# A third score buffer in PSUM for the attention stage, with the context accumulator moved into the transpose buffer

### Which function is being tuned?

```python
scores = jnp.einsum('bhid,bhjd->bhij', q, k) + _alibi_mask(s, NUM_HEADS)[None]
attn = jax.nn.softmax(scores, axis=-1)
ctx = jnp.einsum('bhij,bhjd->bhid', attn, v)
...
x = x + _layernorm(_L0_attn_ref(_layernorm(x, axis=-1), ...), axis=-1)
x = x + _layernorm(_L0_ffn_ref(_layernorm(x, axis=-1), ...), axis=-1)
```

### What was edited?

A third score buffer `psC` is taken, and the phases rotate over three buffers; TensorE begins phase n when ScalarE is done with phase n-3. The bank of 512 f32 columns that `psctx` had is given up: `psctx` becomes a view of the second half of `pspt`, whose first 512 bf16 columns are the odd one of the two transpose buffers. So TensorE waits, ahead of the first transposes into that half, until the context before has been copied out.

```diff
+        psC = ctx.enter_context(nc.psum_tensor("b_psC", [128, 1024], F32))
         pspt = ctx.enter_context(nc.psum_tensor("b_pspt", [128, 2048], BF16))
-        psctx = ctx.enter_context(nc.psum_tensor("b_psctx", [128, 512], F32))
-        psS = [psA, psB]
+        psS = [psA, psB, psC]
+        psctx = pspt.bitcast(F32)[:, 512:1024]
...
-                        ps = psS[pc % 2]
-                        if pc >= 2:
-                            t.wait_ge(sex, pc - 1)
+                        ps = psS[pc % 3]
+                        if pc >= 3:
+                            t.wait_ge(sex, pc - 2)
...
                     if tg >= 2:
                         t.wait_ge(ptv, tg - 1)
+                    if tk == 1 and gs >= 1:
+                        t.wait_ge(ce, gs)
...
-                        ps = psS[pc % 2]
+                        ps = psS[pc % 3]
```

### What did one profiled run look like?

One profiled execution on the slowest core, in us unless ns is written; L12 is line 12 of the kernel. 1 busy time (PEld: TensorE's weight loads), 2 busy tenths in 40 slices (PEclk: granted clock), 3 DMA queues, 4 the chain that ended last, 5 costly groups with the idle time before them and its releaser, 6 DMA issues. The chain is left out here.

```text
span 9322.3 us, 82576 instructions; the slowest of 8 cores (9232.6 to 9322.3 us)
## 1 busy us (share of the span) xinstructions
PE 7007.7 (75%) x30208; PEld 2765.0 (30%) x30208; DVE 2638.2 (28%) x5232; ACT 1678.5 (18%) x2574; POOL 730.2 (8%) x1231
## 2 busy tenths in 40 slices
PE   0096385757777777777777756999699979997997
PEld 0042132322222222222222222333233423342333
DVE  4200000002555555555555533110111011101101
ACT  6211010102222222222222224000100010001001
POOL 0000000000000000000000000013200410140023
PEclk9998697977555555555655577999899989998998
DMA  7912702151000000000000055553555455455544
GB/s 226 202 39 59 123 29 54 44 110 60 15 15 15 26 14 15 14 15 26 15 15 14 4 182 158 121 132 95 149 127 118 117 150 131 97 142 131 127 104 127
DMA packets 686308, 781.93 MB, mean 84 GB/s; under 512 B 235062, under 2 KB 636534, under 8 KB 659128
## 3 DMA queue, kind: packets, MB, share of 16 engines
q0 software_dynamic: 421216, 470.06, 20.6%
q1 hardware_dynamic: 264696, 306.59, 12.0%
HBM read 407.41 MB, written 117.44 MB: 56 GB/s over the span
## 5 line engine op out<-in xcount | busy, mean ns | idle before, releaser
L931 PE MATMUL d_pgu<-d_ha,d_wd 128*128 128x512 bf16 x4096 | 954.9, 399 | 21.3 <-DMA d_wd<-down_u 21.1
L892 PE MATMUL d_pgu<-d_l,d_wg 128*128 128x512 bf16 x4096 | 935.1, 382 | 0.0
L903 PE MATMUL d_pgu<-d_l,d_wu 128*128 128x512 bf16 x4096 | 928.6, 380 | 0.0
L418 PE MATMUL b_pspt<-b_id,b_pb 128*128 128x128 bf16 x5120 | 640.4, 297 | 188.5 <-DVE b_ptb L525 166.4
L1021 DVE TENSOR_SCALAR d_ua<-d_pgu,d_su 128x512 bf16<-128x512 f32 x256 | 192.1, 750 | 1788.5 <-PE d_pgu L903 1788.5
L234 PE MATMUL A2K_pa<-A2K_X,A2K_W 128*128 128x512 bf16 x1024 | 228.4, 385 | 565.9 <-DMA A2K_X<-ln1x_s 565.9
L234 PE MATMUL A2V_pa<-A2V_X,A2V_W 128*128 128x512 bf16 x2048 | 469.5, 392 | 241.5 <-DMA A2V_X<-ln1x_s 241.5
L387 PE MATMUL b_psA<-b_al,b_on 2*128 2x512 bf16 x640 | 295.4, 557 | 420.9 <-ACT b_pb L560 392.4
L831 POOL DMA_DIRECT2D d_wd<-down_u x1024 | 542.9, 572 | 779.8 <-PE d_pgu L931 758.3
L525 DVE COPY b_ptb<-b_pspt 128x512 bf16<-128x512 bf16 x1280 | 533.9, 423 | 242.9 <-PE b_pspt L418 238.4
L931 PEld LDWEIGHTS d_pgu<-d_ha,d_wd 128*128 128x128 bf16 x4096 | 413.5, 102 | 563.4 <-issue 188.7
(11 more groups left out here) (151 smaller groups left out, 5355.6 us busy)
## 6 DMA issues: line engine op xcount, KB each, us to landing
d_wg<-gate_u POOLq DMA_DIRECT2D x64, 2048.0 KB, 10.1
d_wu<-up_u POOLq DMA_DIRECT2D x64, 2048.0 KB, 15.0
d_wd<-down_u POOLq DMA_DIRECT2D x1024, 128.0 KB, 2.3
a_xt<-x_seq SPq DMA_DIRECT2D x32, 1024.0 KB, 6.7
ln1x_s<-a_lnx SPq DMA_DIRECT2D x32, 512.0 KB, 7.8
a_xt<-x_own SPq DMA_DIRECT2D x16, 1024.0 KB, 6.6
A2K_Wf<-qkv_w POOLq DMA_DIRECT2D x16, 1024.0 KB, 11.5
k_s<-A2K_st SPq DMA_DIRECT2D x32, 512.0 KB, 2.6
```

The source lines that it names most:

```text
L418: ins = t.transpose(pspt[:, (tg % 2) * 1024 + r_ * 128: (tg % 2) * 1024 + (r_ + 1) * 128], PB[:, pb0 + r_ * S + tk * 128: pb0 + r_ * S + ( ...
L892: ins = t.matmul(psG, WG[:, (sxg % 2) * 8192 + hh * 512 + i * 128: (sxg % 2) * 8192 + hh * 512 + (i + 1) * 128], L3T[:, hh * 512:(hh + 1) ...
L903: ins = t.matmul(psU, WU[:, (sxg % 2) * 8192 + hh * 512 + i * 128: (sxg % 2) * 8192 + hh * 512 + (i + 1) * 128], L3T[:, hh * 512:(hh + 1) ...
L931: ins = t.matmul(psD[:, hm * 512:(hm + 1) * 512], WD[:, ((idg % 2) * 8 + ii) * 512 + hm * 128: ((idg % 2) * 8 + ii) * 512 + (hm + 1) * 128 ...
```

### What were the times without the change?

| | us |
|---|---|
| time, median of 2 (lowest to highest) | 9573.64 (9545.78 to 9601.49) |
| the profiled execution, its own time | 9323.89 |
| its span, slowest core | 9322.3 |
| spans of the 8 cores | 9232.6 to 9322.3 |
| attention stage, first to last score matmul or transpose | about 2225 to 5365 |
| PE busy | 7007.7 (75%) |
| DVE busy | 2638.2 (28%) |
| ACT busy | 1678.5 (18%) |

### Faster or slower?

The kernel now needs 4.4% less time.

| | before | with the change |
|---|---|---|
| time, median (lowest to highest) | 9589.10 us, 10 runs (9303.28 to 10105.15) | 9191.32 us, 11 runs (8878.98 to 9426.17) |
| ratio, 95% interval | | 0.956 (0.9518 to 0.9602) |
| span of the profiled execution | 9322.3 us | 8906.2 us |
| attention stage, slowest core | 3150.1 us | 2743.3 us |
| PE busy | 7007.7 us | 6804.7 us |

What follows compares the result with a forecast made beforehand. The score phases were taken as a ring over two buffers, paced mostly by TensorE at half clock. Savings of 265 us from waits and slack plus 70 us from the clock, 335 us off 9573.64, gave 9240 us, range 9000 to 9375.

Steps and rivals of the forecast that it cites:

- 265 us by waits and slack: Attention score phases: fewer TensorE waits for ScalarE and one earlier fill save about 16.5 us per head, 265 us for 16 heads.
- 70 us by the clock: Score phases: dense phases may win full clock back, a fill falling to about 1.1 us; up to 200 us, about 70 counted.
- TensorE sets most of the pace, at half clock, and waits 0.8 us in about every second phase: Score phases: unmasked fill about 1.95 us, wait 0.81 us; removed waits save 5, 2.5, 1 us in 16-, 12-, 8-phase slots.
- One more phase is filled inside the wait at a slot's start: Slot start: the 7.78 us wait stays, but one more phase filled inside it takes 1.95 us off what follows.
- The new wait for the context is free: Ahead of the transposes: costs nothing, since VectorE copies the context out before starting the next slot's maxima.
- A slot of 8 phases loses some 3 us: 8-phase score slots: some 3 us saved each, including 1 us of waits for ScalarE and an earlier fill.
- The 6.8 us without a gap at half clock: Score phases before the change: TensorE stayed at half clock through 6.8 us without a gap, so only about 70 us was counted.
- The other side: Slot tail: clock stays half and TensorE arrives sooner only to wait for VectorE, halving the gain, 9440 us; no chance given.
- the ring of fill, maximum and exponential: Score phases: TensorE's fill, VectorE's maximum (1.22 us) and ScalarE's exponential (1.11 us) cycle over two buffers; a third adds slack.

Runs made afterwards that it cites:

- run 28: Not a run label: words from "run 28 us without a gap", said of 16-phase slots with the change, which took 0.956 of the time before.

### Why was the prediction right, and which term was too small?

I had forecast a ratio of 0.965 (9240 of 9573.64 us), and 0.956 (0.9518 to 0.9602) was measured; the median of all runs was 9191.32 us, inside the range of 9000 to 9375 us. The forecast was made of 265 us by waits and slack, which came as forecast, and of 70 us by the clock, which came about twice as large, in other slots and by another mechanism than I had in mind. That the second term helped the sum is luck.

(A slot is four query tiles of 128 rows, a phase one tile against 1024 keys, and a fill the matmuls that write the scores of a phase, with the ALiBi bias, into a buffer. The mask is added in the last phase of a tile.) The main cause is the third score buffer, in two ways. It lets TensorE run through the score phases without waiting for ScalarE, and in the slots of 8 phases TensorE thereby keeps the full clock that it has from the product with V before them. With two buffers and only the context accumulator moved, the kernel took 9297.41 and 9304.02 us against 9273.97 us before, so the move of the accumulator gave nothing. With the third buffer the waits of TensorE's ALiBi matmuls for ScalarE fell from 515.0 us in 257 waits to 277.0 us in 63, the attention stage from 3150.1 to 2743.3 us, and an 8-phase slot from 19.6 to 11.2 us.

- *TensorE sets most of the pace, at half clock, and waits 0.8 us in about every second phase; the third buffer takes these waits away.* Right. I had 5.0 us for a slot of 16 phases and 2.5 us for one of 12. With three buffers but without the fill ahead at a slot's start these slots went from 46.0 to 40.8 and from 35.9 to 33.3 us, 5.2 and 2.6 us.
- *One more phase is filled inside the wait at a slot's start, worth 1.95 us.* Right, in place and size: between the kernel without that fill and the whole change lie 2.2 us in a slot of 16 phases and 2.4 in one of 12. With the whole change the slots of 16, 12 and 4 phases lost 7.5, 5.0 and 1.9 us, where I had 7, 4.5 and 2. That is 14.4 us per head, 230 of the 407 us, and I had 216.
- *The new wait for the context is free.* Right to 0.3%, as the kernel with the accumulator moved alone shows.
- *A slot of 8 phases loses some 3 us, and of the clock I count about 70 us.* This is the term that was too small. I looked for the clock in dense phases that win it back, of which the slots of 12 and 16 phases have the most, and there it did not move; the 8-phase slots I priced by waits and one fill alone, without asking at which clock TensorE enters them. They lost 8.5 us each, 136 us for 16 heads instead of 48. Before, TensorE entered them at full clock, paused 1.27 us behind the second fill, and a pair of matmuls went from 0.59 to 1.01 us. When that one pause was put back and the later ones left out, the slot took 17.3 us, and the trace shows full clock until 1.1 us behind the pause and half clock from there to the end. With three buffers in the 8-phase slots alone, at 11.1 us each, the kernel took 9147.82 against 9273.97 us: 126 us, about 30% of the gain. Transposes and products with V gave 46 us more; behind the 8-phase slots eight transposes took 0.74 us on average instead of 1.01, as they now mostly run at full clock. So by estimate, from these lengths, the clock gave about 88 us above my price of those slots and up to 46 us in the tails, up to 134 us where I had 70.
- *The 6.8 us without a gap at half clock speak against a return of the clock in dense phases.* Right, and more firmly than I used it: the slots of 16 phases now run 28 us without a gap and stay at half clock. The reason was not in the sum: the ALiBi matmuls contract over 2 rows. With three buffers and the same matmuls over 128 rows, of which 126 are zeros, the clock was full some 5.5 us into the dense fills, a slot of 16 phases took 30.9 instead of 38.6 us, and the kernel 8595.19 us.
- *The other side: TensorE reaches the tail sooner only to wait there for VectorE.* It did not happen. The transposes' waits for VectorE's copies went only from 166.4 to 179.1 us.

What the two parts of the change do for the 8-phase slots can't be added: without the third fill ahead they took 17.3 us, with that fill ahead but two buffers' waits behind it 18.5 us, with both 11.2 us, from 19.6.

### What carries over to other kernels?

Price a pause of TensorE not only by its length but by what the clock does behind it: look at the stage in which TensorE enters at full clock, and see in the durations how far it lasts. A third PSUM buffer was worth the most here where the ring of fill, maximum and exponential left TensorE one pause of about a microsecond (1.27 us) at full clock, and a bank for it may be found by letting two tiles that are never alive together share one. Before counting on dense work to win the clock back, check in the trace whether dense stretches of the same mix of matmuls ever have; here two 2-row bias matmuls in each fill held it down, and zero rows that filled them up to 128 were worth 270 to 300 us more.

### What did the runs show of the hardware?

- With two of the four to six matmuls of a fill contracting over 2 rows, TensorE stayed at half clock through 28 us without a gap. With 128 rows in their place it reached full clock, in one slot some 5.5 us behind the wait. The Trainium skill, "TensorE: Matmul & The Clock Gate", section "What's actually happening", has the clock go to 2.4 GHz once the engine has been busy for a sustained stretch. The trace agrees for the product with V (granted clock 0.50 in its first 2.8 us, 1.00 from 5.8 us on) and for the 128-row fills, and differs for the 2-row fills, which look just as busy (14.20 of 14.20 us at 0.50). The runs don't separate whether it is the missing rows or the change of height between matmuls that counts.
- At full clock a single pause of 1.27 us was followed by half clock 0.5 to 1.6 us behind it in fills with 2-row matmuls, in all 15 slots; pauses of 1.48, 1.05 and 1.14 us in one slot left the clock at full where all matmuls had 128 rows, with TensorE busy 9.75 of 15.3 us, but a pause of 1.91 us was followed by half clock there too. The Trainium skill, the same page, section "A second HAM failure mode: psum-queue depth-cycling", says that short idle times between groups of matmuls that cycle through PSUM can make the clock swing; that is what the 8-phase slots before show (full clock, a pause of 1.27 us, half clock), and what those with 128 rows don't.
- The length of the pause alone does not decide: with 2-row matmuls the clock fell within 2.0 us of a pause of 1.70 us in 11 of 15 slots, and outlived it in the other four until the next pause or shortly behind it.
- A step from a pair of matmuls to the next took 0.53 us at full clock and 0.96 us at half where one of them had 2 rows, and 0.43 and 0.85 us where both had 128. So matmuls of 2 rows among matmuls of 128 were slower than matmuls of 128 rows alone, not faster.
